# A fused S4D and routed-LoRA kernel: the first head's linear layer partly in plain fp32, the second head's in another chunk order

## The edit

Head 0's linear layer multiplies chunks 0 to 3 (`PLAIN`) in plain fp32, straight from the masked output `ym` and the loaded words of the weights. Chunks 4 to 7 (`PARTED`) stay split in parts. The weight chunks are loaded and split in the order 4 to 7, 0 to 3 (`MADE`); the last four are split behind head 0's routing. Head 1 takes the chunks in the order 4 to 7, 0 to 3, and splits of its first `y` half are made later. In the start, VectorE makes the coefficients and the taps ahead of the first states, the masks are made between state steps, and the loads and small products are reordered. The heads from 2 on do the same work as before.

```diff
-    DVE_UNITS = 5
     WARM = 36
+
+
+    PLAIN = tuple(range(HALF))
+    PARTED = tuple(range(HALF, NC))
+
+    MADE = PARTED + PLAIN
...
-            for u in range(HALF):
+            for u in MADE[:HALF]:
                 load_unit(u)
             sp.wait_ge(zeros_ready, 1)
             sp.dma_start(bass.AP(k_dram, 0, [[2 * KROW, H], [KROW, 2], [1, P]]), zeros).then_inc(pad_stored, 16)
-            for u in range(HALF, NC):
+            for u in MADE[HALF:]:
                 load_unit(u)
             load_xt(1, 1)
-            sp.dma_start(b2_words[:], b2).then_inc(b2_in, 16)
-            sp.dma_start(bias_rows[:], bass.AP(b_base.tensor, 0, [[0, P], [1, O]])).then_inc(bias_in, 16)
+            sp.wait_ge(u_lo_ready, 1)
+            load_xt(2, 2)
             sp.wait_ge(pad_stored, 16)
             store_k(0)
+            sp.wait_ge(comb_ready, 1)
+            load_tab(1)
             sp.wait_ge(k_stored, 32)
             load_toep(0, 0)
-            sp.wait_ge(comb_ready, 1)
-            load_tab(1)
             load_toep(1, 1)
             load_tab(2)
-            for h in range(UNROLL):
+            sp.dma_start(bias_rows[:], bass.AP(b_base.tensor, 0, [[0, P], [1, O]])).then_inc(bias_in, 16)
+            load_x(0, 0)
+            sp.dma_start(b2_words[:], b2).then_inc(b2_in, 16)
+            sp.wait_ge(u_lo_ready, 2)
+            load_xt(3, 3)
+            for h in range(1, UNROLL):
                 load_x(h, h)
-            for h in range(2):
-                sp.wait_ge(u_lo_ready, h + 1)
-                load_xt(h + 2, h + 2)
...
             group_decay(0)
             preload(ACT.Sin)
             group_sincos(0)
+            weight_high(MADE[0])
 
...
-            weight_high(0)
+            weight_high(MADE[1])
+            weight_high(MADE[2])
             act.wait_ge(early_tab, 5)
             first_state(0)
             cross_terms(0, 0, 1)
-            cross_terms(0, 0, 2)
             act.wait_ge(cur_whole, 1)
             first_mults(2, 3)
-            cross_terms(0, 0, 3)
+            cross_terms(0, 0, 2)
             act.wait_ge(tab_chain, 2)
             first_mults(3, 4)
-            cross_terms(0, 0, 4)
+            cross_terms(0, 0, 3)
             split_state(0, 0)
...
-            split_y(0, 0, 0)
-            split_y(0, 0, 1)
-            weight_high(1)
+
+            split_y(0, 0, 1, 2)
+            weight_high(MADE[3])
             first_state(1)
-            for c in range(1, 3):
-                weight_high(2 * c)
-                cross_terms(1, 1, c)
-                weight_high(2 * c + 1)
-            weight_high(NC - 2)
-            weight_high(NC - 1)
-            split_state(1, 0)
-            act.wait_ge(b2_in, 16)
-            act.activation(b2_hi[:], b2_words[:], ACT.Copy, scale=SCALING).then_inc(b2_hi_ready, 1)
-            act.wait_ge(const_ready, 7)
-            act.activation(parity_r[:], parity[:], ACT.Copy).then_inc(parity_ready, 1)
+            cross_terms(1, 1, 1)
             split_u(2, 2, 32)
+            cross_terms(1, 1, 2)
             act.wait_ge(tab_loaded[2], 32)
             split_g(2)
             split_f(2)
+            split_state(1, 0)
 
...
+                    act.wait_ge(b2_in, 16)
+                    act.activation(b2_hi[:], b2_words[:], ACT.Copy, scale=SCALING).then_inc(b2_hi_ready, 1)
                     split_hw(i)
                 if i_left(i, 1):
                     split_y(i + 1, j + 1, 0)
                     split_y(i + 1, j + 1, 1)
                 if not first:
                     split_hw(i)
-                if i_left(i, 2):
+                if first:
+                    weight_high(MADE[4])
+                    first_state(2)
+                    cross_terms(2, 2, 1)
+                    weight_high(MADE[5])
+                    cross_terms(2, 2, 2)
+                    weight_high(MADE[6])
+                    split_state(2, 0)
+                    weight_high(MADE[7])
+                    act.wait_ge(const_ready, 7)
+                    act.activation(parity_r[:], parity[:], ACT.Copy).then_inc(parity_ready, 1)
+                elif i_left(i, 2):
                     early_states(i + 2, j + 2)
...
             def weight_low(u):
-                dve.wait_ge(wt_hi_ready, u + 1)
+                dve.wait_ge(wt_hi_ready, MADE.index(u) + 1)
+                if u in PLAIN:
+                    dve.wait_ge(words_used, u + 1)
                 dve.tensor_tensor(w_lo[:, u, :], unit_words(u), w_hi[:, u, :].bitcast(F32),
...
-            dve.wait_ge(early_tab, 5)
-            state_step(0, 0, 1)
             stt(coef[:, 2, :], s[1], 2.0, inv, ALU.mult, ALU.mult, 1)
             stt(coef[:, 3, :], s[4], 2.0, inv, ALU.mult, ALU.mult, 1)
             stt(coef[:, 4, :], s[1], -2.0, inv, ALU.mult, ALU.mult, 1)
             settle(0)
             dve.wait_ge(d_in, 16)
             dve.tensor_copy(cur[:, 2:6, :], coef[:, 2:6, 0:GP]).then_inc(cur_whole, 1)
-            state_step(0, 0, 2)
-            dve.wait_ge(lens_ready, 1)
-            for c in (slice(0, HALF), slice(HALF, HALF + 2), slice(HALF + 2, NC)):
-                wide = [P, c.stop - c.start, P]
-                dve.tensor_tensor(mask_cols[:, c, :], len_rowf[:].unsqueeze(1).broadcast_to(wide),
-                                  chunk_pos[:, c].unsqueeze(2).broadcast_to(wide), ALU.is_gt).then_inc(masks_ready, 1)
+            dve.wait_ge(early_tab, 5)
+            state_step(0, 0, 1)
+            state_open(0, 0, 2)
 
             dve.wait_ge(mults_ready, 2 * GP)
             dve.wait_ge(cur_whole, 1)
             dve.tensor_tensor(f_re, term_a[:], term_b[:], ALU.subtract).then_inc(tab_chain, 2)
             dve.wait_ge(tab_chain, 2)
             dve.tensor_tensor(comb[:, 0, :, FCOL], comb[:, 0, :, FCOL], cur[:, 5, :], ALU.add).then_inc(taps_ready, 1)
-            state_step(0, 0, 3)
+            state_close(0, 2)
+            state_open(0, 0, 3)
             split_k(0, k_bank0)
             dve.wait_ge(mults_ready, 4 * GP)
             dve.tensor_tensor(f_im, term_b[:], term_a[:], ALU.subtract).then_inc(tab_chain, 2)
             dve.wait_ge(tab_chain, 4)
             dve.wait_ge(const_ready, 7)
             own_power(dve, 0)
-            state_step(0, 0, 4)
+            state_close(0, 3)
+            dve.wait_ge(lens_ready, 1)
+            state_open(0, 0, 4)
+            mask_part(0, HALF)
+            state_close(0, 4)
             low_states(dve, 0, 0)
-            for c in range(5, NV):
-                state_step(0, 0, c)
+            state_open(0, 0, 5)
+            mask_part(HALF, HALF + 2)
+            state_close(0, 5)
+            state_open(0, 0, 6)
+            mask_part(HALF + 2, NC)
+            state_close(0, 6)
             low_states(dve, 0, 1)
-            split_u(1, 1)
-            split_g(1)
             dve.wait_ge(masks_ready, 3)
             mask_y(0, 0)
+            split_u(1, 1)
             mask_y(0, 1)
-            low_y(dve, 0, 0, 0)
+            split_g(1)
+            weight_low(MADE[0])
             low_y(dve, 0, 0, 1)
-            weight_low(0)
-            weight_low(1)
-            for c in range(1, 3):
-                state_step(1, 1, c)
-                weight_low(2 * c)
-                weight_low(2 * c + 1)
-            weight_low(NC - 2)
-            weight_low(NC - 1)
+            weight_low(MADE[1])
+            state_open(1, 1, 1)
+            weight_low(MADE[2])
+            state_close(1, 1)
+            state_open(1, 1, 2)
+            weight_low(MADE[3])
+            state_close(1, 2)
 
             def head(i, j, t=None):
                 first = isinstance(i, int) and i == 0
                 if i_left(i, 2):
                     split_u(i + 2, j + 2)
                     split_g(i + 2)
-                if first:
-                    dve.wait_ge(b2_hi_ready, 1)
-                    dve.scalar_tensor_tensor(out=b2_lo[:], in0=b2_words[:], scalar=SCALING, in1=b2_hi[:].bitcast(F32),
-                                             op0=ALU.mult, op1=ALU.subtract).then_inc(b2_lo_ready, 1)
                 route(i)
                 if i_left(i, 1):
                     mask_y(i + 1, 0)
+                    mask_y(i + 1, 1)
                     if first:
+                        dve.wait_ge(b2_hi_ready, 1)
+                        dve.scalar_tensor_tensor(out=b2_lo[:], in0=b2_words[:], scalar=SCALING,
+                                                 in1=b2_hi[:].bitcast(F32), op0=ALU.mult,
+                                                 op1=ALU.subtract).then_inc(b2_lo_ready, 1)
                         split_hw(i)
-                    mask_y(i + 1, 1)
-                    low_y(dve, i + 1, j + 1, 0)
+                    else:
+                        low_y(dve, i + 1, j + 1, 0)
                 if j == 1 and t is not None:
                     dve.wait_ge(taps_hi_ready, t + 1)
                     dve.tensor_tensor(taps_lo[:], comb[:, 0, :, FCOL:FCOL + P], taps_hi[:].bitcast(F32),
                                       ALU.subtract).then_inc(taps_lo_ready, 1)
```

(134 more changed lines are left out.)

## The program it belongs to

```python
def cond(u, length, log_dt, C, log_A_real, A_imag, D):
    mask = (jnp.arange(Lq) < length[:, None]).astype(u.dtype)
    u_m = u * mask[:, None, :]
    kernel = _get_kernel(log_dt, C, log_A_real, A_imag, Lq)   # [H, L], from 64 complex modes a head
    y = irfft(rfft(u_m, n=2 * Lq) * rfft(kernel, n=2 * Lq))[..., :Lq]
    y = y + u_m * D[:, None]
    return y * mask[:, None, :]

def ffn(x, W_base, b_base, W_router, A, B):
    base = xf @ W_base.T + b_base
    logits = xf @ W_router.T
    rw, sel = jax.lax.top_k(logits, 2)
    rw = jax.nn.softmax(rw, axis=-1)
    w = jnp.einsum('tk,tke->te', rw, one_hot(sel, 8))
    h = jnp.einsum('td,erd->ter', xf, A)
    lora = jnp.einsum('ter,te,eor->to', h, w, B) * 2.0
    return base + lora

out = x + ffn(cond(x, ...), ...)
```

## Where the time went without the edit

| | |
|---|---|
| median of 3 runs | 1212.04 us (1210.7 to 1213.33) |
| the profiled execution | 1211.83 us, span 1210.1 us |
| TensorE matmul busy | 1188.7 us, 98% of the span |
| VectorE busy | 788.4 us, 65% |
| ScalarE busy | 646.4 us, 53% |
| GpSimd busy | 539.0 us, 45% |
| share of the chain that ended last: TensorE, VectorE, ScalarE | 95%, 3%, 1% |
| TensorE busy from 30 to 63 us | 25.71 us of 33.00 |
| TensorE busy from 101.20 to 119.40 us | 18.20 us of 18.20 |

### One profiled run, no edit

How to read it: one execution, slowest core, us unless ns; L and a number is a source line. 1 busy time by engine, 2 the same in 40 slices (tenths; PEclk the granted TensorE clock), 3 DMA queues, 4 the chain that set the end, 5 groups by cost and what they waited for, 6 DMA issues and landing times.

```text
span 1210.1 us, 22471 instructions
## 1 busy us (share of the span) xinstructions
PE 1188.7 (98%) x6614; PEld 1146.1 (95%) x6614; DVE 788.4 (65%) x2393; ACT 646.4 (53%) x1560; POOL 539.0 (45%) x516
## 2 busy tenths in 40 slices
PE   6899999999999999999999999999999999999998
PEld 5799999999999999999999999999999999999998
DVE  7966666666666665766666666666667666666563
ACT  6754556455464554555455474554555455464450
POOL 1264544446264364534446364354534546354331
PEclk8999999999999999999999999999999999999999
DMA  6432332332332332332332332332332322322310
GB/s 251 133 118 70 120 119 64 122 117 66 122 113 70 121 112 71 121 108 74 122 106 76 122 103 79 121 99 83 121 98 84 122 96 86 122 95 87 122 40 35
DMA packets 57798, 124.32 MB, mean 103 GB/s; under 512 B 6576, under 2 KB 31920, under 8 KB 57776
## 3 DMA queue, kind: packets, MB, share of 16 engines
q1 hardware_dynamic: 57632, 123.53, 31.2%
q0 software_dynamic: 144, 0.52, 0.2%
HBM read 81.46 MB, written 33.69 MB: 95 GB/s over the span
## 4 chain that ended last, share of the span: by engine, by line
PE 95%; DVE 3%; ACT 1%; DMA 0%; issue 0%; SPq 0%; DVEq 0%; ACTq 0%
PE ps_base L1033 66%; PE ps_y L1019 7%; PE ps_base L1045 7%; PE ps_u L1009 6%; PE ps_y L1026 6%; DVE w_lo L755 1%; PE ps_h L1040 1%; PE ps_h L1001 1%; DVE small L688 0%; DVE state L781 0%; DMA tab<-comb 0%; DVE theta L736 0%; DVE state L773 0%; DMA par<-in_prm_dram 0%; PE ps_h L1053 0%
## 5 line engine op out<-in xcount | busy, mean ns | idle before, releaser
L1033 PE MATMUL ps_base<-w_hi,y_hi 128*128 128x384 f32 x1512 | 522.4, 346 | 2.4 <-DVE slots L830 2.4
L1033 PE MATMUL ps_base<-w_lo,y_hi 128*128 128x384 f32 x1512 | 512.6, 339 | 0.0
L1033 PE MATMUL ps_base<-w_hi,y_lo 128*128 128x384 f32 x1512 | 511.9, 339 | 0.0
L1033 PEld LDWEIGHTS ps_base<-w_hi,y_hi 128*128 128x128 f32 x1512 | 284.4, 188 | 7.3 <-issue 2.7
L291 POOL TENSOR_TENSOR s_lo<-state,s_hi 128x384 fp32r<-128x384 f32 x126 | 163.4, 1297 | 283.6 <-ACT s_hi L530 281.1
L1033 PEld LDWEIGHTS ps_base<-w_lo,y_hi 128*128 128x128 f32 x1512 | 284.7, 188 | 0.0
L1033 PEld LDWEIGHTS ps_base<-w_hi,y_lo 128*128 128x128 f32 x1512 | 284.8, 188 | 0.0
L297 POOL TENSOR_TENSOR y_lo<-ym,y_hi 128x512 fp32r<-128x512 f32 x63 | 85.0, 1349 | 316.9 <-ACT y_hi L546 316.9
L781 DVE TENSOR_TENSOR state<-state,ps_y 128x128 f32<-128x128 f32 x384 | 110.1, 287 | 145.0 <-ACT ps_y L525 142.7
L524 ACT ACTIVATE ps_y<-state,tab 64x128 f32<-64x128 f32 x384 | 139.7, 364 | 101.6 <-DVE state L781 97.9
L546 ACT ACTIVATE y_hi<-ym 128x512 fp32r<-128x512 f32 x128 | 78.9, 633 | 146.6 <-DVE ym L786 146.6
(11 more groups left out here) (151 smaller groups left out, 1620.8 us busy)
## 6 DMA issues: line engine op xcount, KB each, us to landing
xt_slot<-in_xt_dram SPq DMA_DIRECT2D x64, 512.0 KB, 3.8
slots<-in_x_dram SPq DMA_DIRECT2D x64, 512.0 KB, 3.6
out_dram<-slots SPq DMA_DIRECT2D x63, 512.0 KB, 2.9
toep<-k_dram SPq DMA_DIRECT2D x64, 128.0 KB, 3.2
tab<-comb SPq DMA_DIRECT2D x126, 64.8 KB, 3.0
w_words<-in_w_all_dram SPq DMA_DIRECT2D x8, 580.0 KB, 9.2
b_words<-in_b_dram SPq DMA_DIRECT2D x1, 512.0 KB, 13.1
bias_rows<-in_b_base_dram SPq DMA_DIRECT2D x1, 512.0 KB, 13.8
```

Of the source, the lines that this page charges most:

```text
L1033: mm = pe.matmul(ps_base[s][:, 0:SEG[s + 1] - SEG[s]], y[:, j % 2, c, :], w[:, c, SEG[s]:SEG[s + 1]], start=(c == 0 and n == 0), stop=(c = ...
```

## Measured

The edit hardly moved the run time (+0.22%).

The changed kernel takes 1214.17 us (median of 17 runs, 1212.91 to 1214.63) against 1211.32 us for the kernel before (median of 17). The ratio is 1.0022 with a 95% interval from 1.0015 to 1.0028: slower, by some 2.7 us by the ratio and 2.85 by the medians.

What follows compares the result with a forecast made beforehand. TensorE never waits from head 2 on, so only the start counts, where it waits for VectorE. Head 2's convolution 5.4 us sooner, less 1 us for the clock, nets 4.4: 1207.6 us, between 1203.5 and 1210.8 (8 in 10).

Steps and rivals of the forecast that it cites:

- With four splits moved away, head 1's convolution starts some 6 us sooner: Head 1's convolution: four weight splits (5.93 us) moved behind head 0's routing let it start some 6 us sooner.
- Taps ahead of states bring perhaps 1 us: In the start: putting taps ahead of states was claimed to add perhaps 1 us of gain.
- A plain fp32 chunk takes 1.9 us against 1.6: Head 0's linear layer: 1.9 us per plain chunk against 1.6 in three fp32r products, about 1.4 us more for four.
- Head 1's linear layer starts near 55.5 us: Head 1's linear layer, which began at 62.94 us, should begin near 55.5.
- The second four splits hold head 2's convolution back to 67.8 us: Head 2's convolution: VectorE's 14 to 15 us from 53 us on put its start near 67.8, against 73.15 before.
- the 4 us foreseen: Ahead of head 2's convolution: a new TensorE wait of about 4 us.
- the 64 put in: Head 2's convolution: TensorE would be ready for it at 64 us.
- The wait may bring a loss of the clock, 1 us at even odds: Behind head 2's new wait: a clock loss like the earlier 1.8 us, at even odds, so 1 us taken off.
- The way to the slower side that the prediction named: Head 2's convolution no sooner than 73.15, then a 1.8 us slow clock stretch: 1213.8 us; slower by over 0.2%: 0.07.

Runs made afterwards that it cites:

- the high parts first: Against the changed kernel, ScalarE makes the four late weight high parts one behind another, ahead of head 2's first states; 1211.32 us, ratio 1.0000.

## Looking back

### Why the prediction was wrong

The prediction was 1207.6 us, some 4 us faster, between 1203.5 and 1210.8. Measured were 1214.17 against 1211.32 us, 0.22% slower. The main cause is the late splitting of four weight chunks on ScalarE and VectorE. Moved behind head 0's routing, it delays head 2's states, so TensorE stands 4.17 us ahead of head 2's convolution, and its clock then falls to 1.2 GHz and takes 2.25 us more. With ScalarE's four late high parts made in one go and nothing else changed, the kernel took 1211.32 us, a ratio of 1.0000 instead of 1.0022. With these splits reduced to 8 columns on both engines, and TensorE's products the same in count and size, it took 1205.54 us, a ratio of 0.9950.

- **With four splits moved away, head 1's convolution starts some 6 us sooner.** Right in mechanism, and 4.56 us in size (47.61 against 52.17 us). With the splits put back ahead of head 1's late states it started at 53.69 us.
- **Taps ahead of states bring perhaps 1 us.** Wrong. Head 0's convolution started at 29.47 us, against 29.40. Before, the last thing TensorE waited for ahead of it was the load of a table. After, TensorE used that table 1.09 us sooner (28.21 against 29.30 us), but then waited for the high part of head 0's own states, which the change had put later (ScalarE began it at 28.69 us, against 28.28).
- **A plain fp32 chunk takes 1.9 us against 1.6.** Right: 1.85 us each. The row it was read from does not give it by columns alone: 0.63 us for 256, scaled to 1160, makes 2.9 us. And four times 0.3 us is 1.2 us, not the 1.4 put in. With the late splits put back early but the fp32 products kept, the kernel took 1212.28 us, a ratio of 1.0008 [0.9999, 1.0018].
- **Head 1's linear layer starts near 55.5 us.** 56.86 us, 6.08 us sooner than before: about right.
- **The second four splits hold head 2's convolution back to 67.8 us.** This is the step that failed. The convolution started at 72.15 us, and of 6.08 us only 0.84 was left. The term was a sum of VectorE's work alone, 14 to 15 us from 53 us on. In fact 17.5 us passed from 54.65: the stretch began 1.65 us later and was some 2.7 us longer. The four low parts took 7.07 us where 5.93 were put in. And VectorE stood 1.54 and 1.05 us inside that stretch for ScalarE's high parts, which stood in their turn behind state steps that VectorE closes. That the wait ahead of the convolution was 4.17 us, as the 4 us foreseen, is luck: TensorE got there at 67.98 us, also 4 us later than the 64 put in. It began head 1's linear layer 1.36 us late and stood in it 0.76 us for the low part of `y`, which the change makes later, and 1.14 us for a weight chunk's. No run changes the place of that part of `y` alone. With the four high parts made in one go the convolution started at 70.08 us and the kernel took 1211.32 us, ratio 1.0000. With only VectorE's low parts reduced to 8 columns it still started at 69.10 us, held by ScalarE.
- **The wait may bring a loss of the clock, 1 us at even odds.** It came, and it cost 2.25 us, since the slow stretch covered the whole convolution. Before, a slow stretch stood in head 1's linear layer instead (10.21 us for products that take 8.43 at full clock); after, the granted clock there is 1.00. With the wait filled by transposes the granted clock stayed at 1.00. Only 1.19 us came back in the stage, mostly because TensorE then stood 0.73 us for GpSimd's low states, and the kernel took 1212.52 us, ratio 1.0015 [1.0005, 1.0024]. The Trainium skill, page "TensorE: Matmul & The Clock Gate", section "What's actually happening", has the clock follow how busy TensorE has recently been, with the two levels 1.2 and 2.4 GHz. By that rule, the trace agrees: 0.52 in the second half of the wait, 1.00 when it was filled.

In sum, the forecast took 5.4 us for the earlier convolution and 1 us off for the clock, a gain of 4.4. The profile shows 0.84 us for the one and 2.25 us for the other, with 0.29 us later on: a loss of 1.7 us. The medians of all runs show 2.85 us; the profiled executions took 1211.83 and 1213.51 us, one above and one below its kernel's median. The 1.15 us between the two differences aren't in these two traces, and their source stays open. A candidate is a slow stretch of the clock at another place. In four of the six variants' profiles, whose code is the changed kernel's up to there, head 0's convolution ran at a granted clock near 0.6, where the changed kernel's own profile has 1.00 (29 to 33 us). The way to the slower side that the prediction named, slower splits and then a slow stretch of the clock, is what happened. The prediction had given all outcomes more than 0.2% slower 7 in 100.

### What to carry to other kernels

Work taken out of one wait goes into another: before moving it, sum the engine's stream up to the next point where TensorE needs it, over both engines that hand the pieces to each other, and count each hand-over as a wait. Where two engines alternate inside a chain, let the one that is ahead make all its parts in one go; here that alone brought back the whole loss. Price a new wait of some us on TensorE together with what the clock takes behind it, and if it is filled, look for what the slow clock had been hiding.

### What the runs showed of the hardware

- The clock's fall is not tied to one length of wait. In the kernel with the high parts first, it fell behind a wait of 1.95 us ahead of head 1's convolution; in the changed kernel's profile a wait of 1.96 us at the same place left it at 1.00. TensorE's stages of the kernel with the high parts first:

```profile
46.00:48.00 2.00, 0.86 (x4) 1.00 0.00 0
48.00:50.00 2.00, 2.00 (x8) 0.61 0.00 0
50.00:52.00 2.00, 2.00 (x6) 0.54 0.00 0
```

- Here the slow stretch lies wholly behind the wait, while TensorE is busy. Of one convolution and its input product, the price was 3.84 us at a granted clock of 1.00 (head 2, kernel before) and 6.09 us where the clock was 0.50 for most of it (changed kernel).
- Runs of the same code can differ by a slow stretch. Ahead of head 0's convolution TensorE stood 2.03 to 2.05 us in all six experiments, with the same code up to there. In two profiles the clock then stayed at 1.00, in four it fell. The stage from 29 to 33 us with the high parts first, and with these and the wait filled:

```profile
29.00:33.00 4.00, 3.99 (x17) 1.00 0.88 269
29.00:33.00 4.00, 4.00 (x11) 0.58 0.88 256
```

- A VectorE subtraction of 128x1160 took 1.37 us with no GpSimd instruction in sight (61.97 us in the changed kernel) and 2.03 us where its first 0.80 us ran beside GpSimd's addition of 128x1024 (55.13 to 58.63 us). That addition took 3.50 us instead of 2.42 on average; beside 8-column subtractions it took 2.40 and 2.42 us. An 8-column subtraction took 0.17 us alone and up to 1.04 us beside GpSimd's work. The Trainium skill, page "SBUF — State Buffer", section "🔬 SBUF: two separate sides", says that such a VectorE instruction, with two inputs in SBUF, and a GpSimd one that reads SBUF lock each other out of a shared port pair. The trace agrees in that both get longer when they overlap.
